# Order of the first stage of a two-layer graph network: all edge counts first, degrees after the first low products, W1's low products by half

## The edit

TensorE now runs all counts from chunk 12 on ahead of the first products with W0, and the degree matmuls behind the first half of the `t_lo` products. VectorE no longer casts `ew_hi` (ScalarE does), makes all one-hot rows first, then `ew_lo`, `t_lo`'s first half and the first half of W0's low part; the adjacency follows. `add_bias(0)` moves behind `wdst_low(4, 4)`. ScalarE makes two of `wdst_r`'s chunks ahead of the degree copies. The products of W1 with `t_lo` wait for each half of `t_lo` by itself and take first the half that is made first.

```diff
--- before.py
+++ after.py
@@ -49,6 +49,7 @@
 PIECE = 2
 PC = DC // PIECE
 C_ORDER = [0, 2, 1, 3]
+LATE_FIRST = [2, 3, 0, 1]
 CAST_W = (1,)
 ROUNDED_W = [s for s in range(NW) if s not in CAST_W]
 B_SCALE = {k: 0.5 if k == 1 else 1.0 for k in range(1, K)}
@@ -314,6 +315,8 @@
                                      accum_out=x_nmean[:, h:h + 1]).then_inc(mean_made, 1)
                 act.wait_ge(mean_made, h + 1)
                 nc.scalar.activation(u[:, h], x_sb[:, h], ACT.Relu, bias=x_nmean[:, h:h + 1]).then_inc(u_made, 1)
+            act.wait_ge(in_ew, 16)
+            nc.scalar.activation(ew_hi[:], ew[:], ACT.Copy).then_inc(ew_hi_made, 1)
             wdst(0, range(2))
             high_of_w0(0)
             for i in range(2):
@@ -327,6 +330,7 @@
                 act.wait_ge(sq_made, h + 1)
             wdst(0, range(2, 4))
             wdst(1, range(4))
+            wdst(0, range(4, 6))
             act.wait_ge(deg_done, 1)
             act.wait_ge(ve_made, 1)
             for h in range(NH):
@@ -334,13 +338,13 @@
                                      scale=ve[:, 0, h:h + 1]).then_inc(degvar_made, 1)
             nc.scalar.activation(deg0[:], deg_ps[:, 0:2 * NH].rearrange("p (h t) -> p h t", t=2)[:, :, 0],
                                  ACT.Copy).then_inc(deg_copied, 1)
-            wdst(0, range(4, 8))
+            wdst(0, range(6, 9))
             for h in range(NH):
                 act.wait_ge(sscale_made, 1)
                 act.wait_ge(sup_done, h + 1)
                 nc.scalar.activation(sup_hi[:, h], sup_ps[h][:], ACT.Copy,
                                      scale=sup_scale[:, h:h + 1]).then_inc(suphi_made, 1)
-            wdst(0, range(8, 11))
+            wdst(0, range(9, 11))
             wdst(1, range(10, 11))
             wdst(0, range(11, 12))
             wdst(1, range(11, 12))
@@ -458,18 +462,15 @@
 
             for c in range(2 * QUAD):
                 onehot_chunk(c)
-
+            for g in range(2, EC // QUAD):
+                onehot_quad(g)
             dve.wait_ge(in_ew, 16)
-            nc.vector.tensor_copy(ew_hi[:], ew[:]).then_inc(ew_hi_made, 1)
-            onehot_quad(2)
             dve.wait_ge(ew_hi_made, 1)
             nc.vector.tensor_tensor(ew_lo[:], ew[:], ew_hi[:].bitcast(F32), ALU.subtract).then_inc(ew_ready, 1)
-            for g in range(3, EC // QUAD):
-                onehot_quad(g)
+            t_low(0)
+            low(0, 0)
             dve.wait_ge(sq_made, NH)
             nc.vector.tensor_scalar(ve[:, 0], x_sq[:], 1.0 / D, EPS, ALU.mult, ALU.add).then_inc(ve_made, 1)
-            t_low(0)
-            add_bias(0)
             dve.wait_ge(eye_made, 1)
             for q in range(NH):
                 dve.wait_ge(counted, 1)
@@ -477,9 +478,9 @@
                                                in1=eye[:, P - q * P:P - q * P + N], op0=ALU.min,
                                                op1=ALU.add).then_inc(adj_made, 1)
             t_low(1)
-            low(0, 0)
             low(0, 1)
             wdst_low(4, 4)
+            add_bias(0)
             for h in range(NH):
                 dve.wait_ge(sscale_made, 1)
                 dve.wait_ge(suphi_made, h + 1)
@@ -687,7 +688,7 @@
             turn(0, u_made, turned)
             count(6, 6)
             turn(1, u_made, turned)
-            count(12, 8)
+            count(12, 20).then_inc(counted, 1)
 
             def high_wait(s):
                 if s in CAST_W:
@@ -702,7 +703,9 @@
 
                 slot = W_SLOT[s]
                 for n, (a, w) in enumerate(terms):
-                    for j, c in enumerate(C_ORDER):
+                    for j, c in enumerate(LATE_FIRST if s == 1 and a else C_ORDER):
+                        if s == 1 and (a, w, h) == (1, 0, 0):
+                            pe.wait_ge(xlo_made, 1 + (c < PC))
                         if s == 1 and (a, w, h) == (0, 0, 0):
                             if c < DC // 2:
                                 pe.wait_ge(xhi_made_act, c + 1)
@@ -735,8 +738,8 @@
                 w0_high(t_lo, p)
 
             w0_t_high(0)
-            count(20, 12).then_inc(counted, 1)
             w0_t_high(1)
+            w0_t_low(0)
             pe.wait_ge(adj_made, NH)
             pe.wait_ge(onesr_made, 1)
             for h in range(NH):
@@ -744,7 +747,6 @@
                     mm = nc.tensor.matmul(deg_ps[:, 2 * h:2 * h + 2], adj[:, q, h * P:(h + 1) * P], ones_r[:, 0:2],
                                           start=q == 0, stop=q == NH - 1)
             mm.then_inc(deg_done, 1)
-            w0_t_low(0)
             w0_t_low(1)
             for h in range(NH):
                 for c in range(DC):
@@ -800,7 +802,8 @@
 
             def z_second(s, ps):
 
-                pe.wait_ge(xlo_made, 2)
+                if s > 1:
+                    pe.wait_ge(xlo_made, 2)
                 for h in range(NH):
                     times_weight(ps, s, h, [(1, 0)], False, False)
 
```

## The computation

```python
# layer 0
h = relu(layernorm(x))
support = h @ W0
adj = zeros(256, 256).at[src, dst].set(1.0) + eye        # each edge once
d = rsqrt(adj.sum(axis=1, keepdims=True))
x = x + d * adj * d.T @ support + bias
# layer 1
h = relu(layernorm(x)); xn = layernorm(h) * gamma + beta
deg = segment_sum(edge_weight, src); norm_w = -dinv[src] * edge_weight * dinv[dst]
out = sum over k = 0..4 of Chebyshev_k(prop, xn) @ W[k].T + cheb_b
x = x + xn @ lin_W.T + lin_b + leaky_relu(out)
```

## The kernel as it stood

| what | before |
|---|---|
| median of three runs (lowest, highest) | 85.86 us (85.84, 85.92) |
| time of the profiled execution | 85.86 us |
| its span in the profile | 84.1 us |
| TensorE matmuls busy (PE) | 80.2 us, 95% |
| VectorE busy (DVE) | 65.6 us, 78% |
| ScalarE busy (ACT) | 47.7 us, 57% |
| GpSimd busy (POOL) | 11.7 us, 14% |
| granted TensorE clock | 9 or more tenths in all 40 slices |
| VectorE, cast `ew_hi` (L463) until its next instruction | 5.54 to 5.63 us |
| VectorE, `ew_lo` (L466) until its next instruction | 6.76 to 6.87 us |
| four degree matmuls (L744), until TensorE's next group | 14.81 to 15.28 us |
| aggregation (L784) begins on TensorE | 19.36 us |
| `weighted(16, 1)` (L768) until `z_second(1)` | 31.43 to 32.15 us |
| GpSimd issues W1's high half (L247) | 19.86 us, 8.7 us to landing |
| first product with W1 (L711) begins on TensorE | 29.50 us |

### One profiled run, no edit

One profiled execution on the slowest core, in us unless ns is written; L12 is line 12 of the kernel. 1 busy time (PEld: TensorE's weight loads), 2 busy tenths in 40 slices (PEclk: granted clock), 3 DMA queues, 4 the chain that ended last, 5 costly groups with the idle time before them and its releaser, 6 DMA issues.

```text
span 84.1 us, 1184 instructions
## 1 busy us (share of the span) xinstructions
PE 80.2 (95%) x398; PEld 64.0 (76%) x398; DVE 65.6 (78%) x112; ACT 47.7 (57%) x92; POOL 11.7 (14%) x21
## 2 busy tenths in 40 slices
PE   6988999999999999999999999999999999999970
PEld 4557777876888786788888888888888888888960
DVE  2799999997995899999999256690487599796670
ACT  6098999758899599789920091650437330330500
POOL 6100340398037220000000020000000000000000
PEclk9999999999999999999999999999999999999999
DMA  0876078999999997199800480004830000000033
GB/s 14 259 258 234 14 160 288 400 399 401 399 403 397 403 401 226 17 281 379 327 2 0 151 348 0 0 0 38 329 132 8 0 0 0 0 0 0 0 125 125
DMA packets 6805, 14.54 MB, mean 173 GB/s; under 512 B 784, under 2 KB 1040, under 8 KB 6800
## 3 DMA queue, kind: packets, MB, share of 16 engines
q1 hardware_dynamic: 5152, 9.23, 34.2%
q0 software_dynamic: 1648, 5.24, 18.9%
HBM read 9.75 MB, written 0.52 MB: 122 GB/s over the span
## 4 chain that ended last, share of the span: by engine, by line
PE 83%; DVE 10%; DMA 2%; issue 1%; DVEq 0%
PE bank L711 23%; PE bank L768 15%; PE bank L848 13%; PE bank L818 11%; PE bank L663 7%; DVE onehot L417 5%; PE bank L722 5%; PE bank L836 3%; PE bank L784 2%; PE bank L752 2%; DMA ed_i<-edges 2%; DVE t_hi L527 1%; DVE wdst_r L433 1%; DVE t L527 1%; DVE t_lo L537 1%
## 5 line engine op out<-in xcount | busy, mean ns | idle before, releaser
L446 DVE TENSOR_TENSOR w_lo<-raw,w_hi 128x1024 fp32r<-128x1024 f32 x14 | 16.4, 1218 | 0.0
L768 PE MATMUL bank<-wdst_r,src_r 128*128 128x512 f32 x64 | 15.5, 391 | 0.0
L306 ACT ACTIVATE wdst_r<-onehot,ew_hi 128x256 fp32r<-128x256 bf16 x32 | 13.8, 501 | 0.0
L768 PEld LDWEIGHTS bank<-wdst_r,src_r 128*128 128x128 f32 x64 | 11.9, 188 | 2.5
L711 PE MATMUL bank<-w_hi,t_lo 128*128 128x512 f32 x44 | 11.1, 392 | 0.1
L711 PE MATMUL bank<-w_hi,t_hi 128*128 128x512 f32 x44 | 11.1, 392 | 0.0
L298 ACT ACTIVATE w_hi<-raw 128x1024 fp32r<-128x1024 f32 x10 | 10.0, 1053 | 1.4 <-DMA raw<-wt 1.4
L818 PE MATMUL bank<-w_lo,t_hi 128*128 128x512 f32 x40 | 9.9, 390 | 0.0
L711 PEld LDWEIGHTS bank<-w_hi,t_lo 128*128 128x128 f32 x44 | 8.2, 188 | 2.2 <-DVE t_lo L537 0.5
L417 DVE TENSOR_TENSOR onehot<-iota,ed 128x512 bf16<-128x512 bf16 (+1 forms) x14 | 9.8, 762 | 0.0
L711 PEld LDWEIGHTS bank<-w_hi,t_hi 128*128 128x128 f32 x44 | 8.2, 188 | 2.0 <-issue 0.3
(11 more groups left out here) (118 smaller groups left out, 118.0 us busy)
## 6 DMA issues: line engine op xcount, KB each, us to landing
raw<-wt SPq DMA_DIRECT2D x6, 1024.0 KB, 6.2
src_r<-onehot POOLq DMA_DIRECT2D x2, 1024.0 KB, 10.2
src_r<-onehot POOLq DMA_DIRECT2D x4, 512.0 KB, 5.3
raw<-w SPq DMA_DIRECT2D x2, 512.0 KB, 5.8
w_hi<-wt POOLq DMA_DIRECT2D x1, 1024.0 KB, 8.7
x_sb<-x SPq DMA_DIRECT2D x2, 256.0 KB, 2.9
row_bias<-rows SPq DMA_DIRECT2D x1, 512.0 KB, 8.4
row_bias<-rows SPq DMA_DIRECT2D x1, 256.0 KB, 2.7
```

The costliest lines, as they stand in the source:

```text
L306: nc.scalar.activation(wdst_r[:, c, part], onehot[:, c // QUAD, 1, c % QUAD], ACT.Copy, scale=scale[:, c:c + 1]).then_inc(made, 1)
L446: nc.vector.tensor_tensor(w_lo[slot][:, part], raw[:, s % RAW, part], w_hi[slot][:, part].bitcast(F32), ALU.subtract).then_inc(wlo_made, 1)
L768: mm = nc.tensor.matmul(aw_ps[m][:], src_r[:, c % SRC_RING, m * P:(m + 1) * P], wdst_r[:, c].rearrange("p t n -> p (t n)"), start=c == 0, ...
```

## On the chip

Change in run time: +0.43%.

| | before | after |
|---|---|---|
| median of 22 runs each | 85.86 us | 86.38 us |
| ratio after/before | | 1.0043, 95% interval 1.0023 to 1.0063 |
| profiled execution, its span | 85.86 us, 84.1 us | 86.31 us, 84.5 us |
| first product of W0's low part on TensorE (L752, now L754) | 17.21 us | 17.50 us |
| aggregation begins (L784, now L786) | 19.36 us | 19.89 us |

A forecast was written before the change was run, and what follows sets the result against it. TensorE, busy 95% of the span, was taken to bound the kernel. Aggregation 0.25 us later less 0.15 us gained at W1 made 0.1 us slower, about 85.97 us, in 8 of 10 cases between 85.65 and 86.4.

The forecast's parts named there:

- TensorE loses 0.65 to 0.7 us to the counts: Before W0's low products on TensorE: counts end near 13.35, high products near 15.3 instead of 14.6, 0.65 to 0.7 us lost.
- Two waits of 0.2 us vanish, for the adjacency and for W0's low part: TensorE's four high products no longer wait for the adjacency, nor eight w_lo products for its second half: 0.2 us each.
- The aggregation begins 0.25 us later than at 19.36: Start of the aggregation on TensorE: after the loss to the counts and two vanished waits, about 0.25 us later than 19.36.
- W1's t_lo by half gives 0.25 us and loses 0.1 again: At W1, 0.25 us come back before z_second; the next products meet w_lo's late second piece, losing 0.1: net gain 0.15.
- The strongest way to slower: Degrees 1.4 us later delay W1's high-half transfer, landing at 30.0 or later, wanted at 29.8: 86.4 us; slower had 0.34.

## Afterwards

### Why the prediction held in its range and missed the slowdown

The forecast was 85.97 us, no difference to speak of, within 85.65 to 86.4; measured were 86.38 us, 0.43% slower. The outcome "slower by over 0.2%" had a chance of 0.34 there, behind 0.41 for "within 0.2%". The main cause is one that the prediction doesn't have: VectorE's bias add, moved behind `wdst_low(4, 4)` (one VectorE instruction of 1.2 us), and GpSimd's power instruction that makes `sup_scale` fall together, and the aggregation on TensorE waits for that scale. With the bias add alone held until the scale was made, the changed kernel took 86.00 us, level with the kernel before (ratio 0.9993, interval 0.9951 to 1.0034), and the aggregation began at 19.53 us instead of 19.89.

- **TensorE loses 0.65 to 0.7 us to the counts.** Right. The last one-hot row came at 12.4 us, the counts ended at 13.26 and the high products at 15.19; 12.45, 13.35 and 15.3 were forecast. With the counts split again as before, TensorE got to W0's low products 0.75 us earlier. But that kernel took 86.39 us all the same, since TensorE then stood 1.16 us for the scale: the order of the counts is not what sets the measured time.
- **Two waits of 0.2 us vanish, for the adjacency and for W0's low part.** Right, the second a little smaller. Eight high products took 1.93 us, 0.97 for four, where four had taken 1.16. The eight products with W0's low part took 2.00 us instead of 2.15.
- **The aggregation begins 0.25 us later than at 19.36.** This is the step that failed. It came 0.53 us later, at 19.89. The sum followed TensorE and the operands that VectorE makes, and left out the third input of this step, the scale from GpSimd. The prediction had seen that the degrees and with them the scales would be 1.4 us later (it was 1.2), but took that only to W1's transfer. A margin wasn't worked out: the scale had ended at 17.08; moved by 1.2 us at its old length it ends at 18.3, 0.4 us before 18.70, when ScalarE took up the support's first half in the run with the bias add held. So lateness alone would have passed, and in that run, with the scale made at 18.47, it did. But the length grew as well, from 1.05 to 1.81 us, and what goes beyond the margin is TensorE's wait of 0.4 us. Without the bias add beside it the step is right: 19.53 is 0.17 us behind 19.36.
- **Why the length grew.** The power of 128x2 numbers took 0.73 us with VectorE idle, 1.23 us beside one VectorE instruction with two inputs in SBUF, 1.81 us beside that and the bias add, and 2.57 and 2.73 us when asked for 0.74 and 0.84 us earlier. In the last three cases it ended at 19.02 to 19.10 us, 0.6 us after the bias add. That fits an instruction that is kept out until VectorE's run of such instructions is over and then takes nearly its length alone; the profile doesn't show what GpSimd does inside it. It works the other way as well: where GpSimd's bias add began first, VectorE's took 1.77 us instead of 0.69. The Trainium skill, page "SBUF — State Buffer", section "SBUF: two separate sides", says that VectorE instructions with two SBUF inputs and GpSimd ones that read SBUF share a pair of ports that one of them holds for a whole instruction while the other stands still. The rows of the two engines' bias adds agree in both directions. Those of the power instructions agree in one alone: in the kernel before, the scale ran from 16.03 to 17.08 us while the second of two `w_lo` instructions began, yet the two took 2.35 us together, as long as without it (1.13 us from one to the next and 1.22 for the last).
- **Would earlier degrees have helped?** They would not. With the degree matmuls put back ahead of the first `t_lo` half the kernel took 86.44 us. And with the bias add alone moved in the kernel before, whose degrees are early, 86.68 us: there the scale was in time, but GpSimd's bias add kept VectorE's waiting, and TensorE stood 0.66 us for `sup_lo`. So the new place of the bias add, with nothing to hold it, costs time with or without the rest of the change.
- **W1's t_lo by half gives 0.25 us and loses 0.1 again.** The mechanism is right, the size isn't. The products with `t_lo` did begin 0.45 us after `weighted(16, 1)` began instead of 0.72, but those with W1's low part then took 2.20 us from their start to that of the next group instead of 1.85: 0.35 us lost, not 0.1. VectorE makes that low part in its own time, and TensorE needs its second half next whatever it did in between. With both halves waited for again the kernel took 86.29 us; from the aggregation to W2 the halves were worth 0.02 us, not 0.15.
- **The strongest way to slower, 86.4 us.** This was the case in which the late degrees hold up W1's transfer. The time came out so, by another road, and that the measured 86.38 us lie just inside the stated range is luck: its upper end equals the price of this case, which did not occur. The transfer of W1's high half was issued at 20.90, took 7.6 us and was there 1.5 us before TensorE wanted it. The late degrees did harm at the first thing that hangs on them, the scale, and not at the last.

What stays open is which gap between two VectorE instructions GpSimd gets. In the kernel before, the scale ended about 0.6 us after the first of two `w_lo` instructions, with the second following at once, so it got in between; the like instruction `dn` (17.06 to 18.18 us) in the same way got in between `w_lo` and `wdst_low(4, 4)`. Where the scale was asked for at 16.37 and 16.47 us, it did not get in at that second place. Between `wdst_low(4, 4)` and VectorE's bias add GpSimd's own bias add got in twice, but the scale in none of four kernels: the changed one, and those with the degrees earlier, the counts split, or W1's products waiting for both halves. No run separates the possible reasons.

Two kernels weren't run: the changed one with the bias add back in its old place, ahead of the adjacency, and one with the counts split and the bias add held. TensorE's lead of 0.75 us with the counts split suggests that the latter would be faster than the one with the bias add alone held.

### What to carry to other kernels

When matmuls are reordered, list every input of the next step with the engine that makes it, the small ones too (here a 128x2 power on GpSimd), and give each its margin; the busiest engine is not the only one that can be late. A short GpSimd instruction on the critical path should have VectorE idle when it comes, or busy with instructions that take at most one input from SBUF: GpSimd's add kept its 1.28 us beside `sup_lo`, though no run shows it for the power instruction. Moving a harmless elementwise add into that moment put the aggregation back by 0.36 us here, all the rest of the change by 0.17. And a wait taken from TensorE brings nothing where the next operand is made by an engine that keeps its own time.

### What the runs showed that was not expected

- A GpSimd instruction can be kept out over more than one VectorE instruction: with the degrees earlier, the scale was asked for at 16.37 us and ended at 19.10, and two boundaries between VectorE instructions passed meanwhile (16.69 and 17.82 us). The Trainium skill, page "SBUF — State Buffer", section "Who interferes with whom", has it that "Issue order, not op shape, decides who blocks"; by that rule the scale, asked for before `wdst_low(4, 4)` and the bias add began, should have gone ahead of both. In this run it didn't, and the measurement decides.
- GpSimd's bias add took 1.28 us with VectorE idle or busy with `sup_lo`, one of whose two large inputs comes from PSUM, and 1.76 to 1.82 us where it began beside `wdst_low(4, 4)`; in two kernels VectorE's bias add came right behind that and took 1.77 us instead of 0.69.
- With VectorE idle beside it, GpSimd takes 0.69 to 0.73 us for a power of 128x2 numbers.
